# Attention and a routed feed-forward on one core: routed blocks written out without a loop, a ring of sixteen experts in attention's room with six of them filled on chip, and five down products of 112 or 128 rows

**Trace summary.** The page is one execution under the profiler, slowest core; times in us unless marked ns, Lnnn a source line. Parts: engine busy times, 40 slices in busy tenths (PEclk is TensorE's granted clock), DMA queues, the critical chain, the costliest instruction groups (busy, mean ns, idle before and its releaser), DMA issues.

```text
span 527.1 us, 12474 instructions
## 1 busy us (share of the span) xinstructions
PE 400.2 (76%) x3581; PEld 258.9 (49%) x3582; DVE 341.1 (65%) x885; ACT 273.6 (52%) x524; POOL 207.8 (39%) x368
## 2 busy tenths in 40 slices
PE   0553695977768496664839369999999999999996
PEld 0422342443424253331414145678777777777775
DVE  8075666788959777895764374546566555656575
ACT  0334576575738567472554232356655655565630
POOL 3430103213451806344242371025555555555560
PEclk9996598777969788795777788999999999999999
DMA  7977545263555537364464349436888888874487
GB/s 219 343 185 218 182 145 188 83 197 133 191 165 167 205 117 240 133 191 155 134 209 155 132 146 323 143 113 191 260 262 257 258 264 263 265 217 138 130 339 299
DMA packets 76737, 104.81 MB, mean 199 GB/s; under 512 B 12630, under 2 KB 57782, under 8 KB 76694
## 3 DMA queue, kind: packets, MB, share of 16 engines
q1 hardware_dynamic: 56886, 70.57, 43.2%
q10 hardware_dynamic: 13712, 15.47, 9.9%
q0 software_dynamic: 6096, 18.23, 9.3%
HBM read 57.33 MB, written 46.91 MB: 198 GB/s over the span
## 4 chain that ended last, share of the span: by engine, by line
PE 47%; DMA 14%; DVE 10%; POOL 8%; issue 8%; SPq 5%; ACT 4%; another core or an unknown queue 2%; ACTq 1%; DVEq 0%; POOLq 0%; PEldq 0%
PE ps L1138 11%; PE ps L1158 8%; DMA split_weights<-pk 7%; DVE nmx L1250 5%; PE ps L954 5%; POOL rows_by_expert L576 5%; PE ps L958 4%; DMA rows_by_expert<-filling 3%; DMA ctxb<-picked_rows 3%; PE ps L1150 3%; PE ps L1120 3%; PE ps L1041 2%; PE ps L937 2%; ACT wide L675 2%
## 5 line engine op out<-in xcount | busy, mean ns | idle before, releaser
L1250 DVE TENSOR_REDUCE nmx<-ps 128x4 f32<-128x1024 f32 x64 | 75.7, 1220 | 33.9 <-PE ps L923 33.6
L1138 PE MATMUL ps<-wide,bxT 128*128 x474 | 83.7, 313 | 0.7 <-ACT bxT L832 0.7
L625 POOL DMA_INDIRECT picked_rows<-by,bid x79 | 77.9, 986 | 15.1 <-POOL tick L624 13.7
L675 ACT ACTIVATE wide<-ps 128x1024 f32<-128x1024 f32 x64 | 62.7, 1017 | 24.9 <-PE ps L937 20.8
L1476 DVE SCALAR_TENSOR_TENSOR bh<-ps,bx,bsg 128x176 f32<-128x176 f32 x79 | 31.7, 401 | 62.1 <-ACT bsg L848 39.9
L832 ACT ACTIVATE bxT<-ps 128x512 f16<-128x512 f16 x79 | 47.2, 597 | 42.0 <-PE ps L1120 18.4
L1158 PE MATMUL ps<-wide,bhT 88*128 x474 | 65.0, 273 | 0.2
L576 POOL DMA_INDIRECT rows_by_expert<-pay,place x48 | 50.0, 1043 | 13.3 <-issue 13.3
L1138 PEld LDWEIGHTS ps<-wide,bxT 128*128 128x128 f16 x474 | 43.1, 98 | 17.1 <-issue 1.0
L954 PE MATMUL ps<-wide,vM 128*32 128x256 f32 x512 | 49.3, 462 | 1.7 <-ACT wide L675 1.7
L520 POOL TENSOR_TENSOR vM<-v,zeros 128x32 f32<-128x32 f32 x64 | 14.7, 267 | 88.1 <-PE ps L958 88.1
(11 more groups left out here) (210 smaller groups left out, 697.3 us busy)
## 6 DMA issues: line engine op xcount, KB each, us to landing
bx<-rows_by_expert ACTq DMA_DIRECT2D x72, 160.0 KB
split_weights<-pk SPq DMA_DIRECT2D x32, 352.0 KB
wide<-split_weights SPq DMA_DIRECT2D x32, 352.0 KB
raw<-in_L_ffn_gate_w SPq DMA_DIRECT2D x32, 176.0 KB
raw<-in_L_ffn_up_w SPq DMA_DIRECT2D x32, 176.0 KB
raw<-in_L_ffn_down_w SPq DMA_DIRECT2D x32, 176.0 KB
split_weights<-pk SPq DMA_DIRECT2D x32, 176.0 KB
wide<-split_weights SPq DMA_DIRECT2D x32, 176.0 KB
```

The costliest lines, as they stand in the source:

```text
L625: nc.gpsimd.indirect_dma_start(PICKED, bass.IndirectOffsetOnAxis(ap=bid[:, j:j + 1], axis=0), by[:, j, :], None).then_inc(placed[j], 16)
L675: act.activation(Pb[:, u % NP, :, :, :], ring(f"B{u}").rearrange("p (i s t) -> p i s t", i=2, s=KT), ACT.Exp, scale=SCALE).then_inc(emptie ...
L1138: last = pe.matmul(ps[:, buf, 0:2 * M], bxT[:, buf, a, k, :], ring_w[:, bass.ds(given[u] + (2 * k + w) * 2 * M, 2 * M)], start=(n == 0), s ...
L1250: dve.tensor_reduce(nmx[:, :, J, 2 * pair:2 * pair + 2, ROW].rearrange("p c g -> p g c"), ring(f"A{u}").rearrange("p (i c s) -> p i c s", ...
```

**Old kernel.**

- median of 3 runs: 526.91 us (526.83 to 531.02)
- the profiled execution's own time: 528.98 us
- its span in the trace: 527.1 us, 12474 instructions
- TensorE busy: 400.2 us (76%)
- VectorE busy: 341.1 us (65%)
- ScalarE busy: 273.6 us (52%)
- GpSimd busy: 207.8 us (39%)
- DMA: 104.81 MB, mean 199 GB/s
- granted TensorE clock, mean: 0.877 of full speed

**Reference program.**

```python
# x, ctx: (8, 128, 256); 16 heads of 8 channels
x = x + tanh(g_xattn) * xattn(layernorm(x), ctx, Wq, bq, Wk, bk, Wv, bv, Wo, bo)
x = x + tanh(g_ffn) * ffn(layernorm(x))

def ffn(x):                       # 1024 rows of 256; 32 experts, M = 176
    scores = sigmoid(x @ w_router)
    # 4 of 8 groups by their two best of scores + corr_bias, then the best 6 experts
    combine = scores at the 6 chosen experts, 0 elsewhere
    routed = sum over experts e of combine[:, e] * (silu(x @ gate_w[e]) * (x @ up_w[e])) @ down_w[e]
    shared = silu(x @ sh_gate) * (x @ sh_up) @ sh_down      # hidden 352
    return routed + shared
```

**Change tried.**

- `blocks` writes all 81 steps out; the loop is gone on all four engines.
- The hidden values of 176 rows are cut 112 + 64 instead of 88 + 88. The first 112 rows need three products. The last 64 stand twice among 128 partitions: the raw down weights are loaded twice (to partitions 0 to 63 and 64 to 127), of which the lower copy keeps the high part and the upper one is replaced by the low part; so the product with the high hidden values takes high and low weights at once, and one more takes low hidden values. VectorE writes the 64 columns of the hidden values twice, so each block has one more instruction on it, and each expert's down weights take two low instructions instead of one. An expert's down part in `PACK` is 128 x 768 instead of 88 x 1024.
- `load_expert` issues five transfers instead of three, the first of them after the setup's memsets.
- The ring has 16 slots and `wide` is laid out anew, with the attention's stacks, `pick`, `vM` and `nmx` behind slot 5. Experts 0 to 5 (`HELD`) are split straight into slots 0 to 5 and never stored. Stores count in two semaphores by buffer; a store is issued before the loads of r+4 and no longer waits for the store before it. ScalarE waits first for a store at expert 8.
- After attention's last product SyncE reads experts 6 to 11, then come the filling rows and the first blocks' rows, then experts 12 to 15, and then expert e+16 when the last block of e is done.

The core of the diff:

```diff
-WR = 8
+WR = 16
-WD = 2 * 2 * T
+WD = 3 * T
+MA = 112
+MT = M - MA
+MP = M + MT
-EARLY = 2 * NJ * NG * T // (WX // 2)
+HELD = 6
+HELD_FIRST = 12
...
+        def split_of(r, i, kind):
+            if kind * 4 + i < HELD:
+                whole = ring_w[:, WX * r:WX * (r + 1)]
+            else:
+                whole = pk[:, i % 2, :]
...
-            first = 2 * WB - 1
-            rounds = (NB - (WB - 1) - first) // WB
-            steps(0, 0, first)
-            with eng.Fori(0, rounds) as t:
-                steps(first, t * WB + first, WB)
-            steps(first, first + WB * rounds, NB + 2 - first - WB * rounds)
+            steps(0, 0, NB + 2)
...
-                sp.dma_start(draw[:, par, :, :], down.rearrange("(c p) n -> p c n", p=MH)).then_inc(w_in[par], 16)
+                sp.dma_start(draw[0:MA, par, 0, :], down[0:MA]).then_inc(w_in[par], 16)
+                for p in (0, 64):
+                    sp.dma_start(draw[p:p + MT, par, 1, :], down[MA:M]).then_inc(w_in[par], 16)
+            sp.wait_ge(memsets, 11)
...
                     sp.wait_ge(w_lo, r * 2 + 2)
+                    if kind * 4 + i >= HELD:
+                        sp.dma_start(PACK[r, :, 0:WW], pk[:, i % 2, 0:WW]).then_inc(stored[i % 2], 16)
+                        sp.dma_start(PACK[r, :, WW:], pk[:, i % 2, WW:]).then_inc(stored[i % 2], 16)
                     if kind < B - 1:
                         load_expert(i, gate_w[r + RAW], up_w[r + RAW], down_w[r + RAW])
...
-                    if kind > 0 or i > 0:
-                        sp.wait_ge(stored, r * 32)
-                    sp.dma_start(PACK[r, :, 0:WW], pk[:, i % 2, 0:WW]).then_inc(stored, 16)
-                    sp.dma_start(PACK[r, 0:MH, WW:], pk[0:MH, i % 2, WW:]).then_inc(stored, 16)
...
-            for e in range(WR):
-                if e == EARLY:
-                    sp.wait_ge(p_used, 4 * B)
+            sp.wait_ge(p_used, 4 * B)
+            for e in range(HELD, HELD_FIRST):
                 fetch_expert(e, e)
...
+            for e in range(HELD_FIRST, WR):
+                fetch_expert(e, e)
...
-                if kind > 0 or i > 1:
-                    act.wait_ge(stored, (r - 1) * 32)
+                if kind * 4 + i >= HELD + 2:
+                    act.wait_ge(stored[i % 2], (r - HELD - i % 2) * 16)
...
+            def turn_hidden(dst, src):
+                pe.transpose(dst[:, 0:128], src[:, 0:128], ident[:, :])
+                return pe.transpose(dst[:, 128:256], src[:, MA:MP], ident[:, :])
+
+            def down_products(dst, T_of, weight, start, stop):
+                main, both = slice(0, MA), slice(0, 128)
+                terms = ((0, 0, main, 0), (0, 0, main, 1), (1, 0, main, 0), (0, 1, both, 2), (1, 1, both, 2))
+                for n, (a, c, rows, w) in enumerate(terms):
+                    last = pe.matmul(dst, T_of[rows, a, c, :], weight(rows, w), start=(start and n == 0),
+                                     stop=(stop and n == 4))
+                return last
...
-                    dve.scalar_tensor_tensor(out=bh[:, buf, :], in0=ps[:, buf, M:2 * M],
-                                             scalar=bx[:, j, bass.ds(expert + T, 1)], in1=bsg[:, buf, :],
-                                             op0=ALU.mult, op1=ALU.mult).then_inc(bh_done, 1)
+                    for k, s in ((0, 0), (M, MA)):
+                        last = dve.scalar_tensor_tensor(out=bh[:, buf, k:k + M - s], in0=ps[:, buf, M + s:2 * M],
+                                                        scalar=bx[:, j, bass.ds(expert + T, 1)], in1=bsg[:, buf, s:M],
+                                                        op0=ALU.mult, op1=ALU.mult)
+                    last.then_inc(bh_done, 1)
```

More of the change, by code:

```diff
@@ L210, in build @@
         bsg = sb("bsg", [128, 2, M])
[L211 to L212 removed]
+        bh = sb("bh", [128, 2, MP])
+        bhT = sb("bhT", [128, 2, 2, 2, 128], F16)
         by = sb("by", [128, WB, T])
@@ L291, in build @@
         bx_in = [sem(f"bx_in{j}") for j in range(WB)]
-        stored = sem("stored")
+        stored = [sem("stored0"), sem("stored1")]
         experts_in = sem("experts_in")
@@ L429, in period @@
                         load_expert(i, sh_gate_w[:, half], sh_up_w[:, half], sh_down_w[half, :])
-                    if kind > 0 or i > 0:
-                        sp.wait_ge(stored, r * 32)
-                    sp.dma_start(PACK[r, :, 0:WW], pk[:, i % 2, 0:WW]).then_inc(stored, 16)
-                    sp.dma_start(PACK[r, 0:MH, WW:], pk[0:MH, i % 2, WW:]).then_inc(stored, 16)
             periods(sp, period)
-            sp.wait_ge(stored, 32 * NE)
+            sp.sem_inc(experts_in, 16 * HELD)
+            sp.sem_inc(downs_in, 16 * HELD)
+            for par in range(2):
+                sp.wait_ge(stored[par], 16 * (NE - HELD))
             def fetch_expert(e, u):
-                if not (isinstance(e, int) and e == 0):
-                    sp.wait_ge(experts_in, e * 16)
+                sp.wait_ge(experts_in, e * 16)
                 sp.dma_start(ring_w[:, WX * u:WX * u + WW], PACK[e, :, 0:WW]).then_inc(experts_in, 16)
-                if not (isinstance(e, int) and e == 0):
-                    sp.wait_ge(downs_in, e * 16)
-                sp.dma_start(ring_w[0:MH, WX * u + WW:WX * (u + 1)], PACK[e, 0:MH, WW:]).then_inc(downs_in, 16)
-            for e in range(WR):
-                if e == EARLY:
-                    sp.wait_ge(p_used, 4 * B)
+                sp.wait_ge(downs_in, e * 16)
+                sp.dma_start(ring_w[:, WX * u + WW:WX * (u + 1)], PACK[e, :, WW:]).then_inc(downs_in, 16)
+            sp.wait_ge(p_used, 4 * B)
+            for e in range(HELD, HELD_FIRST):
                 fetch_expert(e, e)
@@ L1050, in turn @@
                     pe.wait_ge(hT_lo, i - 1)
-                for c in range(2):
-                    last = pe.transpose(ps[0:MH, bank, 128 * c:128 * c + 128], h[:, buf, MH * c:MH * c + MH],
-                                        ident[:, :])
-                last.then_inc(hT_filled, 1)
+                turn_hidden(ps[:, bank, 0:256], h[:, buf, :]).then_inc(hT_filled, 1)
             def down(i):
@@ L1061, in down @@
                     pe.wait_ge(acc_done, k - 1)
-                n = 0
-                for c in range(2):
-                    for a, w in ((0, 0), (0, 1), (1, 0)):
-                        last = pe.matmul(ps[:, bank, 0:T], hT[:, par, a, c, :], D[:, par, c, w, :],
-                                         start=(par == 0 and n == 0), stop=(par == 1 and n == 5))
-                        n += 1
-                last.then_inc(y_done, 1)
+                down_products(ps[:, bank, 0:T], hT[:, par, :, :, :], lambda rows, w: D[rows, par, w, :],
+                              par == 0, par == 1).then_inc(y_done, 1)
             def shared(i):
```

90 lines of the change are left out of this document (43 added, 47 removed).

**Outcome.** The kernel now needs 4.5% less time.

The changed kernel takes 503.44 us (median of four, 502.36 to 504.69) beside 526.87 us for the one before: a ratio of 0.9546, with a 95% interval of 0.9498 to 0.9595. The forecast was 503.0 us, faster by over 1%. The profiled execution took 504.69 us with a span of 502.8, against 528.98 and 527.1. The span is 24.3 us shorter.

| stretch | before | after | gained | forecast |
|---|---|---|---|---|
| start to the first gate product of block 0 | 343.93 | 334.21 | 9.7 | 9.8 |
| of it: to the last "unknown" release of the attention | 294.28 | 284.64 | 9.6 | 9.0 |
| of it: from there to the first gate product | 49.65 | 49.57 | 0.1 | 0.8 |
| first gate product to the last needed write | 152.48 | 137.50 | 15.0 | 15.1 |
| last needed write to the end | 30.7 | 31.1 | -0.4 | 0 |

The account below looks back on a forecast made before the run. The prediction took store waits to bound the early attention and TensorE the block stage. Its terms 9.0 + 8.1 + 7.0 + 0.8 = 24.9, less 1.0 for instruction fetches, gave 23.9 and a median of 503.0 us, range 497 to 514.

Parts of the forecast that it names:

- the second term: Block stage: five down products instead of six, 1.90 us a block over 69 blocks, 7.0 us gained, bounds 0 and 7.6.
- No loop, 8.1: Block stage: the seven loop boundaries before block 68 go, 8.1 us gained, bounds 4 and 8.1.
- Ring of sixteen: Expert fetches into the larger ring: no expert can be late, none was late before, so no gain.
- Held experts, 9.0: Attention: six experts kept on chip remove ScalarE's waits for stores, 9.0 us gained, bounds 4 and 12.4.
- the 4.5 of the forecast: Attention period 0: two VectorE idle times of 2.66 and 1.89 us both go, 4.5 us gained.
- Later stores worth nothing: Attention from 140 us on: the chain does not run through stores, so removing their shorter waits gains nothing.
- Five more transfers and a later filling, at nothing: Start: five transfers a load instead of three make the spare-row fill about 4 us later, at no cost.
- Shared expert, 0.8: Shared expert's stage: sixteen passes, each one product shorter, 0.8 us gained, bounds 0 and 1.8.
- Instruction fetches, minus 1.0: Straight code: 1.0 us taken off the summed gain for more instruction fetches.
- The tail, 31: From the last needed write to the end: the stretch should still be about 31 us.
- rivals A to D: A: block stays 2.00 us, 0.14; B: stalls moved, 0.12; C: fetches stall, 0.06 and 0.03; D: pads delay blocks, within forecast.
- A: Block stage: block stays at 2.00 us, VectorE or ScalarE replacing TensorE as bound; gain falls by 7.0, 510 us; chance 0.14.

Follow-up runs that it names:

- sixth_blocks: Changed kernel with a redundant sixth down product in each routed block; 510.62 us, ratio 0.9707.
- sixth_shared: Changed kernel with sixteen redundant down products in the shared expert's stage only; 506.26 us, ratio 0.9600.
- dve_one: Changed kernel with one more VectorE instruction of 64 columns in each routed block; 507.62 us, ratio 0.9632.
- pads_eight: Changed kernel with eight of the thirty-two filling writes on ScalarE's queue instead of sixteen, the others on SyncE's; 503.56 us, ratio 0.9539.
- held_none: Changed kernel with no expert held on chip, new store order kept, twelve fetches ahead of the filling rows; 516.77 us, ratio 0.9765.
- held_none_six: Changed kernel with no expert held on chip, new store order kept, six fetches ahead of the filling rows; 506.58 us, ratio 0.9603.
- old_stores: Changed kernel, six experts held, with SyncE's old order: loads of r+4, wait for the store before, then store of r; 507.7 us, ratio 0.9590.
- loop_back: Changed kernel with the block stage's loop of eight blocks put back; 516.56 us, ratio 0.9783.
- ring_eight: Changed kernel with a ring of eight experts instead of sixteen, two fetched ahead of the filling rows; 511.3 us, ratio 0.9705.
- dve_three: Changed kernel with three more VectorE instructions of 64 columns in each routed block; 517.85 us, ratio 0.9808.

**Why the prediction was right, step by step.**

*Total and block stage.* 503.0 forecast, 503.44 measured. That it is this close is partly luck. Against the forecast the held experts gave 0.6 more, the shared stage 0.7 less, the blocks 0.1 less, the end lost 0.4, and the 1.0 for instruction fetches was not there; these cancel to 0.4. The two terms of the block stage, 8.1 and 7.0, came out as 15.5 up to block 70 (147.1 less 131.6), because the pitch is 1.887 instead of the 1.90 that I took. sixth_blocks confirms the second term as 7.3 with TensorE as the bound. Two slips of the forecast change nothing here: 71 blocks count and not 69 (71 times 0.11 is 7.8), and the upper end of the range adds up to 514.9, not "about 514".

*No loop, 8.1: right in sum, wrong as a part.* The step "the ten straight blocks are the measured price of a block without a boundary" holds only as long as the experts arrive. In the old kernel the same edit gained 3.0 us, and with a ring of eight the new kernel loses 5.8 again. The step that failed is "*Ring of sixteen* ... No expert can be late; none was late before either, so there is no gain". None was late at the old pace. I had the DMA share of 0.86 in the earlier trace rows and did not divide the fetches into the time: 24 fetches, each behind the one before. So the 8.1 were met because the same change also had the ring that I had put at nothing: luck, as far as the parts go.

*Held experts, 9.0.* By the two profiles 9.6, by two profiles of the old attention (294.28 and 291.11 us to the last "unknown" release) and nine of the new (281.1 to 287.0, mean 283.9) about 8.8. Part of that goes with TensorE's clock and not with the change. From the scaling of expert 28 to that release four of the nine (sixth_blocks, sixth_shared, dve_one, pads_eight) need 56.3 to 56.5 us at a mean granted clock of 0.76, the other five 59.7 to 60.6 at 0.68 to 0.71, and both old profiles 60.9 at 0.71. Against the five alone the gain is 7.7 us. The two profiles of before and after are both of the slower kind, so the 9.6 does not owe anything to this.

The parts were off. From the scaling of expert 0 to that of expert 4, which ends period 0, the two old profiles took 28.3 and 28.8 us, the nine new ones 25.2 to 25.5: 3.2 gained for the 4.5 of the forecast. VectorE is busy 18.7 of after's 25.3 us, and where it waits now it waits for score products:

```profile
33.16 3.49 DVE L1262 TENSOR_REDUCE wide<-ps 128x4 f32<-128x1024 f32 x3 [2.00 <-PE ps L937]
...
42.29 2.41 DVE L1262 TENSOR_REDUCE wide<-ps 128x4 f32<-128x1024 f32 x2 [2.53 <-PE ps L937]
```

The granted clock of this period is 0.53 in after and 0.74 in before, but sixth_shared and dve_one at 0.70 took 25.4 and 25.5, so it is not the clock that keeps the rest of the 4.5. And the gain is not mainly that of holding: held_none (27.3) and held_none_six (25.5), whose attention is the same, lie between the old kernel and the new, and the whole of held_none_six lost 2 to 3 us. A store that is issued ahead of the loads and waits for no other store gives most of the 9; held experts in the old order give the same in period 0 (old_stores 25.3). Either part would have been nearly enough.

*Later stores worth nothing.* Right (old_stores).

*Five more transfers and a later filling, at nothing.* Right in cost, wrong in size: I put the fill 4 us later. It was issued at 18.78 instead of 15.68, but SyncE was released only 0.5 us later, at 34.49 instead of 33.98.

*Shared expert, 0.8.* Measured 0.1 between the two profiles. Passes with two filling writes keep ScalarE's 1.94 us, and VectorE's pair holds the transposes behind it. The remaining passes should have saved a little and did not show it; with a spread of 2 us in this stage between profiles of the same code, a term of 0.8 can't be judged, and sixth_shared did not settle it.

*Instruction fetches, minus 1.0.* Not seen. In after the DMA queues for 394 to 454 us show five transfers of instructions on one queue and seven on the other (packets, MB, share of 16 engines), and TensorE has no idle time beside them.

```profile
q8 instruction: 5, 0.08, 0.5%
q14 instruction: 7, 0.06, 0.3%
```

The Trainium skill (Runtime: NRT & Kernel Launch, section Instruction fetch mechanics) says that the next page streams in while the current one runs. The trace agrees for straight code: 67 distances in a row at 1.88 or 1.89 us. That page has a taken branch force a fetch only where its target lies outside of the two pages in place; the forecast's "each loop turn would cost a fetch" takes that for granted of this loop, and no run shows where its target lies.

*The tail, 31.* 31.1 where it was 30.7. The rivals A to D did not come about; A was one VectorE instruction away, and the ones I had not listed, an expert late and a ring that prevents it, were nearer than all of them.

**What to carry to other kernels.**

When an edit makes a stage faster, divide everything that feeds it anew: so many transfers, each behind the last, of so many us, against the new time of the work that eats them, and in its thinnest stretch (here 23 experts in 39 blocks), not on average. A change of several parts must be priced in the combination, since here the loop's removal was worth 3.0 us alone and 12.3 as the last part. And take the same code's profiles beside each other before reading tenths of a microsecond a period out of two of them.

**What the runs showed of the hardware.**

- A loop boundary of the block stage cost 1.16 us in the kernel before and about 1.7 in loop_back, which has five products a block and one VectorE instruction more. The pauses have no releaser on record, and from 408 to 485 us no instruction transfer showed beside them in the kernel before; what they are is open.
- At the end of the attention thirteen of the fourteen profiles have 4.4 to 4.7 us that end on a release which no record explains, as in the earlier trace rows (in held_none the chain shows one such stretch of 31.7 us instead). A second such pause, some 20 us earlier, came and went between kernels whose attention is the same (2.6 us in ring_eight, 5.0 in dve_three, none on the chain in sixth_blocks and none in after). It does not explain the spread of 281 to 287 us by itself: after has no such pause on its chain and ends at 284.6, dve_three has it and ends at 284.1.
- What goes with the spread is the granted clock. From 265 to 275 us TensorE is busy 9.68 us in after and in sixth_blocks alike, with 90 instructions at a clock of 0.57 in the one and 138 at 0.87 in the other. Why it differs between profiles of the same code is open.

```profile
265.00:275.00 10.00, 9.68 (x90) 4.30 (x86) 3.48 (x13) 3.82 (x7) 2.21 (x4) 0.57 0.00 0
...
265.00:275.00 10.00, 9.68 (x138) 5.04 (x130) 4.58 (x27) 5.36 (x6) 2.38 (x4) 0.87 0.05 18
```

- An instruction of 64 columns on VectorE adds 0.19 us behind one of 176 (0.59 for the pair, 0.40 alone), and 0.22 in a row of three.
- Reading an expert of 544 KB back took 4.1 to 4.4 us from one issue to the next while the DMA engines were busy 0.81 to 0.90 of the time in ring_eight.
